# New leads in the list scheduler of a fused audio tower: every engine's order of the same steps is played anew

**Trace summary.** The page is one execution under the profiler, slowest core; times in us unless marked ns, Lnnn a source line. Parts: engine busy times, 40 slices in busy tenths (PEclk is TensorE's granted clock), DMA queues, the critical chain, the costliest instruction groups (busy, mean ns, idle before and its releaser), DMA issues.

```text
span 2684.1 us, 42289 instructions
## 1 busy us (share of the span) xinstructions
PE 2188.0 (82%) x12283; PEld 1611.6 (60%) x12283; DVE 1935.8 (72%) x5507; ACT 1954.5 (73%) x3553; POOL 1722.1 (64%) x1541
## 2 busy tenths in 40 slices
PE   4787779999999999999999999999898888887000
PEld 2454457676666676666666666667676777776000
DVE  4578885787789898888998988889876644445222
ACT  4767777898888889788998887888877776556000
POOL 0035543333777767774777776777767677667776
PEclk8888889999999999899999998999989998878555
DMA  7423333333444444443444433343334455544110
GB/s 160 199 105 124 123 119 98 98 104 100 116 133 116 116 121 125 120 129 104 112 121 118 114 106 92 109 120 110 103 95 125 137 164 154 143 136 141 38 33 25
DMA packets 441408, 309.09 MB, mean 115 GB/s; under 512 B 55519, under 2 KB 420811, under 8 KB 437477
## 3 DMA queue, kind: packets, MB, share of 16 engines
q1 hardware_dynamic: 361140, 208.39, 26.6%
q0 software_dynamic: 73728, 65.37, 9.7%
q10 hardware_dynamic: 6320, 32.63, 3.1%
HBM read 158.66 MB, written 181.40 MB: 127 GB/s over the span
## 4 chain that ended last, share of the span: by engine, by line
PE 40%; ACT 28%; DVE 14%; issue 10%; POOL 7%; DMA 0%; ACTq 0%; SPq 0%; POOLq 0%; DVEq 0%
PE PS L848 8%; PE PS L860 8%; POOL yg L1141 7%; PE PS L772 4%; PE PS L854 3%; ACT hT L1088 3%; ACT s_t L1081 2%; PE PS L645 2%; PE PS L833 2%; ACT xT L1073 2%; ACT ff L1002 2%; PE PS L734 2%; PE PS L638 2%; PE PS L641 1%; ACT yo L1094 1%
## 5 line engine op out<-in xcount | busy, mean ns | idle before, releaser
L1124 POOL DMA_INDIRECT xs<-xtok,rows x768 | 833.6, 1085 | 671.7 <-DVE rows L1437 346.0
L1141 POOL DMA_INDIRECT yg<-ys,rows x768 | 886.3, 1154 | 281.9 <-issue 244.9
L860 PE MATMUL PS<-wdn,hT 64*128 x2560 | 389.8, 296 | 84.3 <-ACT hT L1088 83.1
L860 PEld LDWEIGHTS PS<-wdn,hT 64*128 64x128 f32 x2560 | 330.3, 199 | 196.3 <-issue 193.1
L848 PE MATMUL PS<-wgu,xT 128*128 x2560 | 392.2, 300 | 17.1 <-ACT xT L1073 15.8
L848 PEld LDWEIGHTS PS<-wgu,xT 128*128 128x128 f32 x2560 | 341.2, 205 | 90.8 <-issue 74.5
L1094 ACT ACTIVATE yo<-PS 128x512 f32<-128x512 f32 x320 | 189.2, 591 | 92.0 <-PE PS L860 90.7
L854 PE MATMUL PS<-eye,p_t 128*64 128x128 f32 x1280 | 209.0, 289 | 51.0 <-DVE p_t L1494 50.2
L1487 DVE TENSOR_SCALAR s_t<-s_t 128x256 f32<-128x256 f32 x320 | 102.7, 323 | 198.9 <-ACT s_t L1078 197.0
L1503 DVE TENSOR_TENSOR yg<-yg,gates 126x768 f32<-126x768 f32 x128 | 121.9, 952 | 139.3 <-DMA yg<-ys,rows 139.3
L854 PEld LDWEIGHTS PS<-eye,p_t 128*64 128x64 f32 x1280 | 144.3, 118 | 125.9 <-DVE p_t L1494 68.7
(11 more groups left out here) (260 smaller groups left out, 4721.2 us busy)
## 6 DMA issues: line engine op xcount, KB each, us to landing
xa<-xs SPq DMA_DIRECT2D x320, 256.0 KB
ys<-yo SPq DMA_DIRECT2D x320, 256.0 KB, 2.6
xs<-yg ACTq DMA_DIRECT2D x24, 1152.0 KB, 4.4
xs<-xtok,rows POOLq DMA_INDIRECT x768
yg<-ys,rows POOLq DMA_INDIRECT x768
hs<-h SPq DMA_DIRECT2D x32, 252.0 KB
hr<-hs SPq DMA_DIRECT2D x32, 252.0 KB
out<-hr SPq DMA_DIRECT2D x32, 252.0 KB
```

The costliest lines, as they stand in the source:

```text
L860: last = mm(M[:, t], hT[:, t], wdn[:, bass.ds(e, 128)], start=True, stop=True)
L1124: pool.indirect_dma_start(xs[s % COPIES][0:ROWS[s], :], bass.IndirectOffsetOnAxis(ap=rows[:, b % HELD, i:i + 1].bitcast(u32), axis=0), xto ...
L1141: pool.indirect_dma_start(yg[0:T, n % YB, j * D:(j + 1) * D], None, ys[s % COPIES][0:ROWS[s], :], bass.IndirectOffsetOnAxis(ap=rows[:, b % ...
```

**Timings so far.**

| what | value |
|---|---|
| time, median of 3 runs | 2677.54 us (2673.23 to 2685.19) |
| the profiled execution's own time | 2685.91 us |
| its span | 2684.1 us |
| TensorE matmul busy | 2188.0 us (82%), 12283 instructions |
| TensorE weight load busy | 1611.6 us (60%) |
| VectorE busy | 1935.8 us (72%), 5507 instructions |
| ScalarE busy | 1954.5 us (73%), 3553 instructions |
| GpSimd busy | 1722.1 us (64%), 1541 instructions |

**Task.**

```python
def reference(x, ...):
    h = _L0_tok_ref(x, Wf, bf, Wi, bi, Wh, bh)      # recurrence: softplus, exp, cumlogsumexp over time
    h = h + _L0_attn_ref(_layernorm(h), ...)        # retention, 8 heads; norm; gelu feed-forward 128->512->128; norm
    h = h + _L0_ffn_ref(_layernorm(h), ...)         # routed and shared experts
    return h

def _L0_ffn_ref(x, ...):
...
    topk_p, topk_i = jax.lax.top_k(router_probs, K)                 # K = 6 of E = 64
...
    expert_in = jnp.zeros((E, C + 1, D), x.dtype).at[se, safe_slot].set(x_flat[st])
...
    hg = jnp.einsum('ecd,efd->ecf', expert_in, w_gate)
    hu = jnp.einsum('ecd,efd->ecf', expert_in, w_up)
    expert_out = jnp.einsum('ecf,edf->ecd', jax.nn.silu(hg) * hu, w_down)
...
    sparse = jax.ops.segment_sum(fg[:, None] * expert_out.reshape(-1, D), dst, num_segments=N + 1)[:N]
    return shared_out + sparse.reshape(B, S, D)
```

**Change tried.** The dictionary LEAD gets other numbers for every step. The units of the first two segments get leads of their own (unit0, unit1), which due looks up by the unit's segment. PATIENCE, which let VectorE choose among the steps that can start within 0.38 us of its earliest moment, becomes empty, so every engine chooses only among the steps that can start at the earliest moment itself. WORK, the durations, the buffers, the segments and every instruction of a step stay as they are.

```diff
--- before.py
+++ after.py
@@ -157,28 +157,32 @@
 HOP, LANDING, TRANSFER = .17, 3.8, 1.46
 PERIOD = 80.0
 LEAD = {
-    "a1": {"x": 2958, "zf": 20934, "z0": 532, "zi": 17920, "z1": 5377, "zh": 17370, "z2": 21416, "mag": 16537, "er": 14261, "exp": 18060,
-          "log": 19368, "l3": 19232, "u": 18246, "ax": 15768, "v": 19483, "m": 20038, "step": 13014, "exps": 14024, "s": 18501,
-          "logx": -664, "sp": 15181, "w": 17388, "expw": 5749, "h": 20443},
-    "a2": {"center": 7590, "sq": 5899, "hb": 4265, "var": 9584, "rs": 7097, "src": 8137, "kv": 17904, "kvb": 8652, "q": 9981, "g": 3010,
-          "qe": 7375, "ge": 5923, "gm": 3462, "gsig": 14312, "gs": 3462, "outer": 12574, "bd": 7124, "mix": 17941, "osq": 8167,
-          "den": 2592, "ove": 5411, "ors": 9323, "on": 17687, "turn": 7689, "og": 7283, "wo": 9183, "r": 7445},
-    "b1": {"sq0": 394, "var0": 1617, "rs0": 2385, "x1": 2385, "fc1_0": 2869, "hp0": 547, "fc1_1": 2823, "hp1": 2978, "fc1_2": 75,
-          "hp2": 7730, "fc1_3": 9075, "hp3": 20344, "gelu": 3232, "hs0": 14242, "hs1": 4063, "hs2": 1864, "fsq01": 14659, "s01": 575,
-          "fsq23": 3216, "s23": -1315, "ssum": 5814, "var1": 18189, "msq": 1186, "vs": 10715, "rs1": 20383, "fc2": 17398,
-          "spread1": 4361, "rsb": 17816, "r2": 1291},
-    "b2": {"center2": 5666, "sq2": 11296, "var2": 13184, "rs2": 16124, "h1": 4991, "center3": 6598, "sq3": 8562, "var3": 8724,
-          "rs3": 7031, "xf": 6303, "xt": 6104, "xtok": 8279},
-    "rt": {"router": 22910, "top": 24097, "match": 18538, "mask": 20201, "rank": 19714, "exp": 21099, "pos": 18872, "gates": 22916,
-          "pages": 20137, "keys": 20917, "rows": 3362, "pick": 20778},
-    "sh": {"sh_g": 10133, "she": 10309, "shm": 13317, "shs": 8040, "shg": 4845, "sh_u": 10826, "sh_h": 11112, "sh_d": 10068,
-          "h1s": 16362, "store": 14868},
-    "seg": {"table": 4142, "tabm": 3783, "row": 4351, "scatter": 2592, "landed": 9543},
-    "unit": {"load": 2684, "T": 3047, "xT": 2676, "G": 2648, "ge": 10650, "gm": 2207, "L": 2190, "h": 2959, "H": 12179, "hT": 2413,
-          "Y": 1661, "yo": 3673, "put": 19539},
-    "comb": {"gather": 22793, "weigh": 14804, "turn": -3467, "loadh": 14790, "out": 18799, "put": 11734},
+    "a1": {"x": -165, "zf": 9044, "z0": -2086, "zi": 2408, "z1": -6115, "zh": -521, "z2": -2280, "mag": 1002, "er": -2837, "exp": 14365,
+          "log": 2281, "l3": 13463, "u": 5969, "ax": 19999, "v": -2698, "m": 10061, "step": 1353, "exps": -1959, "s": -3219,
+          "logx": -5190, "sp": 8276, "w": -2875, "expw": -938, "h": -4613},
+    "a2": {"center": 916, "sq": 11226, "hb": 224, "var": 1654, "rs": 1949, "src": -182, "kv": 1207, "kvb": 4191, "q": 4006, "g": 450,
+          "qe": 557, "ge": 1028, "gm": 3086, "gsig": 85, "gs": 652, "outer": 6666, "bd": 1507, "mix": 1836, "osq": -483, "den": -3259,
+          "ove": 479, "ors": 796, "on": 1164, "turn": -730, "og": 320, "wo": 47, "r": -5381},
+    "b1": {"sq0": 105, "var0": 9712, "rs0": 12420, "x1": 18, "fc1_0": -1364, "hp0": -2820, "fc1_1": -2155, "hp1": 915, "fc1_2": -5354,
+          "hp2": 10455, "fc1_3": 650, "hp3": 1780, "gelu": 7376, "hs0": 6765, "hs1": -1528, "hs2": -117, "fsq01": 1573, "s01": -272,
+          "fsq23": 1254, "s23": -4603, "ssum": 5070, "var1": 3559, "msq": -3599, "vs": 975, "rs1": 648, "fc2": 8657, "spread1": -2188,
+          "rsb": -1685, "r2": -862},
+    "b2": {"center2": 2960, "sq2": 4294, "var2": 1533, "rs2": 1673, "h1": -363, "center3": 1625, "sq3": 100, "var3": 2363, "rs3": 1136,
+          "xf": -6429, "xt": 943, "xtok": 729},
+    "rt": {"router": 4756, "top": 29055, "match": 22351, "mask": 35308, "rank": 3736, "exp": 3488, "pos": 2584, "gates": -6082,
+          "pages": 16119, "keys": 29825, "rows": 14568, "pick": 11550},
+    "sh": {"sh_g": 6051, "she": 2493, "shm": 7594, "shs": 9072, "shg": 9245, "sh_u": 4002, "sh_h": 8946, "sh_d": 6050, "h1s": 9808,
+          "store": -1990},
+    "seg": {"table": 9532, "tabm": 29294, "row": 7928, "scatter": 2835, "landed": -1544},
+    "unit0": {"load": -1639, "T": -594, "xT": -189, "G": -970, "ge": -352, "gm": -667, "L": -488, "h": -1243, "H": -1425, "hT": -194,
+          "Y": -222, "yo": -1768, "put": 738},
+    "unit1": {"load": 1752, "T": -591, "xT": -1713, "G": -954, "ge": -1744, "gm": 205, "L": 471, "h": -252, "H": 693, "hT": -5422,
+          "Y": -10706, "yo": 1221, "put": 9186},
+    "unit": {"load": 3339, "T": 507, "xT": 573, "G": 450, "ge": -519, "gm": -267, "L": 543, "h": 49, "H": 337, "hT": -480, "Y": 223,
+          "yo": -300, "put": 9346},
+    "comb": {"gather": 9751, "weigh": 1356, "turn": 991, "loadh": 135, "out": 882, "put": -4893},
 }
-PATIENCE = {"DVE": 0.38}
+PATIENCE = {}
 
 
 class Schedule:
@@ -256,15 +260,16 @@
     def due(self, key):
 
         line, name, i = key
-        turn, kind = float(i), name
+        turn, kind, lead = float(i), name, line
         if line == "unit":
             s = UNIT_SEG[i]
             turn = FIRST[s] + SEGS[s] * (i - UNIT0[s]) / UNITS[s]
+            lead = f"unit{s}" if s < 2 else "unit"
         elif line in ("seg", "comb") and name[-1].isdigit():
             turn, kind = i + 0.25 * int(name[-1]), name[:-1]
         elif line == "seg":
             turn = float(LAST[i] if name == "landed" else FIRST[i])
-        return PERIOD * turn + LEAD[line][kind]
+        return PERIOD * turn + LEAD[lead][kind]
 
     def run(self):
         left, then = {}, {}
```

**Estimate beforehand.** TensorE and GpSimd were taken to share the limit in the middle, GpSimd alone at the end. Two thirds of the 57 us gather backlog would go: 2677.5 - 38 = 2640 us, range 2585 to 2705.

**After the run.** The kernel now needs 0.64% less time.

The changed kernel takes 2661.12 us, as the median of its runs, against 2677.54 us before: a ratio of 0.9936, with a 95% interval of 0.9919 to 0.9953, or 16 us less. Its profiled span is 2660.0 us against 2684.1 us. The profiled execution of the kernel before took 2685.91 us, 8 us over the median, and that of the changed kernel 2661.78 us, so the profiles lie 24 us apart and the medians 16. Lines of kernel.py after LEAD stand five lower than before, so the units' down matmuls of L860 are L865 now, and the gathers of L1141 are L1146.

A forecast was written before the change was run, and what follows sets the result against it.

The forecast's parts named there:

- Nothing is added, and only idle engines or a backlog can give time: Whole kernel: same instructions in another order, so gains come only from idle engines or a backlog carried to the end.
- TensorE's last unit moves by little: Last unit's down matmuls, starting at 2476 us: TensorE, busy 272.7 of 300 us early, leaves only 27 us to fill.
- The backlog behind the last unit shrinks: After 2480 us: 38 gathers of the segment before the last, 57 us, are backlog; about two thirds go, 38 us.
- Scatters come earlier, and GpSimd is fed sooner: Early stretch, 114 transfers in 300 us instead of 200: front steps (fc1_0, turn, src, wo) go before or beside units.
- In the middle TensorE and GpSimd share the limit: Middle: TensorE busy 375 of 400 us, GpSimd issuing 260 and 269 indirect transfers in 400 us, one each 1.5 us.
- The front's steps delay the units, 2720 us: Strict queues put the front first; TensorE's last unit ends 40 us later, at 2520, backlog kept; chance of slower 0.25.

**Why the prediction was wrong.**

The prediction was 2640 us, 38 us less, within 2585 to 2705 us. Measured were 2661.12 us, 16.4 us less (ratio 0.9936, 0.9919 to 0.9953). The direction and the range held; the size was more than twice too large.

**The main cause of the outcome.** The change has two parts that work against each other, and their net is small. The new leads with PATIENCE kept at 0.38 us took 2623.43 us (ratio 0.9816, 0.9775 to 0.9857), about 50 us less than the kernel before; emptying PATIENCE on top of them gives some 33 us of that back. In the profiles the new leads bring the last of the units' down matmuls from 2476.1 to 2409.9 us, and the emptied PATIENCE puts it back to 2470.6 us. The leads of their own for the first two segments' units do nothing for the time that the runs could tell from noise: without them the kernel took 2658.80 us (ratio 0.9938).

**What adds up to the time.** In each of these kernels the span is the moment when the last of the units' down matmuls starts (the last unit's, for short), plus the gathers of earlier segments still to be issued then, plus 147 us for the last segment's 96 gathers and the closing steps. The rows are one profile each, and a profile's last unit moves by some 6 us without a reason in the edit:

| kernel | last unit, us | gathers behind it | backlog x 1.43 us | sum | span |
|---|---|---|---|---|---|
| before | 2476.1 | 138 | 42: 60 | 2683 | 2684.1 |
| changed | 2470.6 | 126 | 30: 43 | 2661 | 2660.0 |
| before, PATIENCE emptied | 2511.6 | 98 | 2: 3 | 2662 | 2664.2 |
| changed, common unit leads | 2482.4 | 113 | 17: 24 | 2653 | 2654.5 |
| changed, PATIENCE 0.38 | 2409.9 | 141 | 45: 64 | 2621 | 2620.3 |

Where one switch or one set of leads moved the last unit by itself, the backlog took up part of it or more: 35.5 us later against 57 us less backlog on the old leads, 61 us later against 21 us less on the new ones, 12 us earlier against 19 us more for the leads of the first two segments' units. In the whole change both terms fell a little. Most of what the units gained on the way was lost again before the end: segment 4's units ended 75 us earlier (1785 instead of 1860 us), segment 5's 68, segment 6's 18 and segment 7's 6 us, while the front, 75 us behind at its last scatter (2227 instead of 2152 us), still had steps to run. That the late front took the lead back is argued from these times and not tried.

Point by point:

- "Nothing is added, and only idle engines or a backlog can give time": right. GpSimd's busy time is 1722.1 us before and 1725.9 us after, TensorE's 2188.0 and 2193.7.
- "TensorE's last unit moves by little", since it is busy 272.7 of 300 us and has 27 us to fill: it moved by 5.5 us in the changed kernel, no more than two profiles of the same order may differ by, but not for the reason given. With PATIENCE kept, the same leads moved it by 66 us. Of these, 28 us were idle time up to the last unit (268 instead of 296 us) and 38 us were busy time (2142 instead of 2180 us), which the same matmuls took less at a mean granted clock of 0.94 instead of 0.93. The prediction took the busy time for a floor and had no term for the clock. The Trainium skill, page "Perfetto Trace Analysis", section "Identifying the Most-Contended Engine", warns that the busy time of matmuls is not a good measure of how close TensorE is to its limit, since matmuls are pipelined, and points to the busy share of the weight loads. The trace agrees that the two differ: from 1000 to 1400 us the matmuls were busy 375 us and the weight loads 273.
- "The backlog behind the last unit shrinks": the mechanism was right, and this is the term of the sum that was mis-sized. Forecast were two thirds of 38 gathers, 38 us; measured were 12 of 42, 17 us, in profiles that lie 24 us apart where the medians lie 16. Nothing in the profile gave the two thirds. GpSimd's waits for the weighing between 2100 and 2450 us, where the prediction saw the backlog grow, fell only from 33.7 to 25.8 us. That the backlog costs time is shown: leaving out 80 of the seventh segment's gathers cut 36.5 us from the kernel before (2636.92 us). That it makes up most of the lead is not: with these gathers left out of both kernels the lead went from 24 to 10 us between the profiles, but only from 16.4 to 11.9 us between the medians, within their noise.
- "Scatters come earlier, and GpSimd is fed sooner": wrong. By 600 us it had issued 186 transfers before and 173 after, and the last scatter ended at 2227 us instead of 2152. The units went first, not the front: segment 0's units ended at 615 instead of 666 us, and the first gather came at 626 instead of 675. Counting what goes beyond 0.30 us in every gap over 0.31 us between transfers as a hole, GpSimd stood 316 us before and 292 us after. This equals the profiles' gain, as it must with the same 1536 transfers in one string, and up to 600 us it was not gained.
- "In the middle TensorE and GpSimd share the limit": wrong for GpSimd. With 128 of its 1536 transfers left out, 183 us of work, the kernel before took 2655.12 us, 22 us less, about what the last segment's share of them takes (16 of 1.43 us, 23 us), and segment 5's units ended at 2125 instead of 2121 us. A pitch of 1.5 us over a whole stretch looked like saturation, but GpSimd stood in waits for the front's rows and for the weighings, 71 us between 674 and 2477 us, and they grew to 194 us.
- "The front's steps delay the units, 2720 us", the way to the other side: the front was the one that fell behind, by 75 us at the last scatter, and the units didn't.
- What the sum lacked: a term for the emptied PATIENCE. It was one word of the diff against 164 numbers of LEAD, and it weighed some 33 us. On the old leads it is worth 9 us the other way (2668.37 us, ratio 0.9971, 0.9947 to 0.9996): the last unit 35.5 us later, the backlog 57 us less. So its sign hangs on the leads it stands with.

The Trainium skill, page "PSUM — Partial Sum Buffer", section "Engine vs sequencer instructions", says that the queues of ScalarE, VectorE and GpSimd are strictly first in, first out. The traces agree as far as they go: with a sixth of the gathers left out, GpSimd waited 108.5 us instead of 34.9 for VectorE's ysum and 85.6 instead of 35.7 for its rows, and its transfers ran in the same order in both traces.

What stays open: why 0.38 us of patience on VectorE carries the last unit 61 us further forward under the new leads. Up to that moment TensorE was busy 2142 instead of 2187 us and idle 268 instead of 284, at a granted clock of 0.94 instead of 0.92, so 45 of the 61 us came with the clock; whether the lists brought the higher clock by keeping TensorE fuller wasn't tried. That lists without it serve a front step where a unit's step would be ready a moment later is argued from the scheduler's rule, and no run isolated such a pair. TensorE's share in the pace of the middle wasn't tried either. The two kernels with every sixth gather left out lie 34 us apart by their medians, twice the 16 us of the full kernels, and no run says why.

**What to carry to other kernels.**

Where every engine runs a fixed list, split a schedule's change into its switches and its numbers before pricing it, and price each alone: here one emptied switch gave back some 33 of 50 us. Compare the granted clock too before taking an engine's busy time for fixed. Take the end apart as last producer plus backlog plus the last segment's own tail, and forecast each term; in these kernels a later producer mostly left a smaller backlog, so neither may be moved alone. A steady pitch on an engine shows its limit only if taking work from it moves the stage: count its waits for others first.

**What the runs showed that I had not expected.**

- Removing 128 of GpSimd's indirect transfers changed neither the pitch of the others (1.435 against 1.432 us, waits left out) nor the other engines' progress up to the end of segment 6's units (2291 against 2290 us).
- In the last stretch, with TensorE busy 4.4 of 110 us, its granted clock was 0.50, the lower of its two levels (1.2 of 2.4 GHz). Only 16 matmul instructions fall there; if all of them took twice the time that they take at the upper level, as a down matmul does (579 against 271 ns), the lower clock cost 2 us, an estimate.
